# Two sets of gate tensors, row-half scores, more interleaving, and TensorE matmuls with unread results

### What is the reference?

```python
x = x + 0.5 * L0_ffn(layernorm(x))    # "s1": top-2 of 8 SwiGLU experts (F 176) + shared SwiGLU (704)
x = x + L0_attn(layernorm(x))         # "a": local attention, 16 heads of 128, rope, window 128
x = x + 0.5 * L0_ffn(layernorm(x))    # "s2": same weights
x = x + 0.5 * L1_ffn(layernorm(x))    # "d1": decoder
x = x + L1_attn(layernorm(x))         # "rg": gated recurrence
x = x + 0.5 * L1_ffn(layernorm(x))    # "d2": decoder, same weights

def L1_ffn(x):                        # sequences of 128 tokens
    h = x + attention(rmsnorm(x, ln1_w))        # "d1a": 32 heads of 64, 8 key/value heads, causal
    return h + moe(rmsnorm(h, ln2_w))           # "d1m": top-2 of 8, F 1024, relu(h w1) * (h w3) w2

def L1_attn(x):                       # R = 320
    h = silu(x @ w1.T + b1)
    h = conv1d(h, conv_w, dilation=2, taps=4) + conv_b
    r, i = sigmoid(wa h + ba), sigmoid(wx h + bx)
    log_a = -8 * r * softplus(lam)
    h = linear_scan(a=exp(log_a), b=sqrt(max(1 - exp(2 * log_a), 0)) * (i * h))
    return h @ w2.T + b2
```

### Which lines change?

The diff does several things at once. TensorE runs bfloat16 matmuls whose results nobody reads ahead of and behind every norm's turns, and in the decoder's mixtures behind the logits and the counts. The decoder attention's scores are twelve matmuls of 64 rows each instead of six of 128, with exponentials earlier in ScalarE's order. The SwiGLU mixtures' shared units are interleaved with the router, and the count comes after the fourth unit. The additions of the gathered results are divided: one part comes earlier, in the decoder on GpSimd. In the recurrence the gate tensors exist twice, weight splits are moved in time and between engines, the large load waits for the mixture's stores, the last block is split and multiplied by halves, and the next norm's statistics follow each addition.

```diff
+    def keep_busy(self, bank, count):
+
+        moving = self.ones16[:, :].unsqueeze(1).broadcast_to([P, BANK // P, P])
+        for _ in range(count):
+            self.nc.tensor.matmul(self.psum[:, bank, :], self.ident16[:, :], moving, start=True, stop=True)
...
+        c.keep_busy(3, 14 if self.measured_early else 34 if self.first is not None else 24)
         for t in range(NT):
             pe.wait_ge(self.xn_ready, self.turns * NT + t + 1)
...
+        c.keep_busy(5, 8)
...
-    LOGITS_BANK, COUNT_BANK = 4, 5
+    LOGITS_BANK, COUNT_BANK = 6, 7
...
         i.then_inc(self.logits_ready.sem, 1)
+        if not self.shared:
+            self.core.keep_busy(4, 36)
...
         i.then_inc(self.counted.sem, 1)
+        if not self.shared:
+            c.keep_busy(4, 112)
...
+        meanwhile()
...
-    def add_results(self, dve):
+    def add_results(self, dve, j):
         c, v = self.core, self.core.nc.vector
-        dve.wait_ge(*self.router.share_ready(1))
-        for k in range(2):
-            dve.wait_ge(*self.y_stored[k](16 * ((STEPS + 1 - k) // 2)))
-        for j in range(TOPK):
-            dve.wait_ge(*self.fetched[j](16 * NT))
-            for t in range(NT):
-                if j:
-                    dve.wait_ge(*self.added(t + 1))
-                v.scalar_tensor_tensor(c.x[:, t, :], self.back[j][:, t, :], self.router.share[:, j, t:t + 1],
-                                       c.x[:, t, :], ALU.mult, ALU.add).then_inc(self.added.sem, 1)
+        dve.wait_ge(*self.fetched[j](16 * NT))
+        for t in range(NT):
+            if j:
+                dve.wait_ge(*self.added(min(t + 1, self.FIRST_ADDS)))
+            v.scalar_tensor_tensor(c.x[:, t, :], self.back[j][:, t, :], self.router.share[:, j, t:t + 1],
+                                   c.x[:, t, :], ALU.mult, ALU.add).then_inc(self.added.sem, 1)
...
-    EARLY, LATE_TILES = 5, 2
+    EARLY, LATE_TILES = 4, 2
+    COUNT_AT = 3
...
-                if counting and j == 0:
+                if counting and j == self.COUNT_AT:
                     self.router.count(pe)
-                    pe.wait_ge(*self.router.slots_ready(1))
...
+        begun = [0]
+
+        def meanwhile():
+            j = begun[0]
+            hidden(self.units[0][j])
+            if j:
+                low(self.units[0][j - 1])
+            begun[0] += 1
+
+        self.router.vector(dve, self, meanwhile)
+        shared(self.units[0], begun[0])
...
+        late = self.units[1]
+        shared(late, 0, len(late))
+        dve.wait_ge(*self.router.share_ready(1))
+        self.add_results(dve, 0)
+        shared(late, len(late))
+        for k in range(2):
+            dve.wait_ge(*self.y_stored[k](16 * ((STEPS + 1 - k) // 2)))
+        self.add_results(dve, 1)
+        dve.wait_ge(*self.added(TOPK * NT))
         take(range(early, NT // 2), self.PAIRS * NT)
-        dve.wait_ge(*self.taken(NT // 2))
-        self.add_results(dve)
...
-            for b in range(2):
+            if not self.rope:
+                ge(pe, self.exp_ready, 2 * n)
+                for m in range(2):
+                    for x, y, first in (("hi", "lo", True), ("lo", "hi", False), ("hi", "hi", False)):
+                        for b in range(2):
+                            rows = slice(b * self.d, (b + 1) * self.d)
+                            q = {"hi": self.qkT.hi, "lo": self.qkT.lo}[x][rows, self.buffer(parity), m, u * P:(u + 1) * P]
+                            key = {"hi": self.kT.hi, "lo": self.kT.lo}[y][rows, self.buffer(parity), keys]
+                            nc.tensor.matmul(out[:, 2 * b + m, :], q, key, start=first and m == 0, stop=False,
+                                             skip_group_check=True)
+                for b in range(2):
+                    nc.tensor.matmul(out[:, 2 * b:2 * b + 2, k - P:k], c.ident16[:, :],
+                                     self.mask[:, L - P:L].unsqueeze(1).broadcast_to([P, 2, P]),
+                                     start=False, stop=True, skip_group_check=True).then_inc(self.s_ready, 1)
+            for b in range(2 if self.rope else 0):
                 ge(pe, self.exp_ready, 2 * n + b - 1)
-                if self.rope:
-                    for h in (2 * b, 2 * b + 1):
-                        product(nc, out[:, h, :], qkT[:, h, u * P:(u + 1) * P], qkT[:, self.pairs, keys], True, False)
-                        i = nc.tensor.matmul(out[:, h, :], c.ident16[:, :], self.mask[:, L - k:L],
-                                             start=False, stop=True)
-                else:
-                    product(nc, out[:, 2 * b:2 * b + 2, :], qkT[:, b, u * P:(u + 1) * P],
-                            self.kT[:, self.buffer(parity), :, keys], True, False)
-                    i = nc.tensor.matmul(out[:, 2 * b:2 * b + 2, k - P:k], c.ident16[:, :],
-                                         self.mask[:, L - P:L].unsqueeze(1).broadcast_to([P, 2, P]),
+                for h in (2 * b, 2 * b + 1):
+                    product(nc, out[:, h, :], qkT[:, h, u * P:(u + 1) * P], qkT[:, self.pairs, keys], True, False)
+                    i = nc.tensor.matmul(out[:, h, :], c.ident16[:, :], self.mask[:, L - k:L],
                                          start=False, stop=True)
                 i.then_inc(self.s_ready, 1)
...
+                if u < NT and not self.rope:
+                    exps(g, u)
...
+        back = self.back[0][:, :, :]
+        pool.wait_ge(*self.router.share_ready(1))
+        pool.wait_ge(*self.fetched[0](16 * NT))
+        g.tensor_tensor(back, back, self.router.share[:, 0, :].unsqueeze(2).broadcast_to([P, NT, C]),
+                        ALU.mult).then_inc(self.first_scaled.sem, 1)
+        pool.wait_ge(*self.first_scaled(1))
+        g.tensor_tensor(c.x[:, :, :], back, c.x[:, :, :], ALU.add).then_inc(self.added.sem, 1)
+        for k in range(2):
+            pool.wait_ge(*self.y_stored[k](16 * ((STEPS + 1 - k) // 2)))
...
+        r1, i1, a1 = (self.rest[:, j * T:(j + 1) * T] for j in range(3))
+        m1 = self.hf[:, :, :].rearrange("p s n -> p (s n)")
+        self.r, self.i, self.a, self.m = (r0, r1), (i0, i1), (a0, a1), (m0, m1)
...
+        for k in range(2):
+            sp.wait_ge(*self.prev.y_stored[k](16 * ((STEPS + 1 - k) // 2)))
         sp.dma_start(self.rest[:, :], w["turned"][:, self.AHEAD:]).then_inc(self.loaded, 16)
...
+    def split_ahead(self, pool):
+        pool.wait_ge(self.ahead_loaded, 16)
+        for n, (to, raw) in enumerate(self.parts(0)):
+            raw = raw.rearrange("p (k n) -> p k n", k=to.hi.shape[1])
+            round_part(self.core, to.hi[:, :, :], raw).then_inc(self.ahead_hi, 1)
+            pool.wait_ge(self.ahead_hi, n + 1)
+            self.core.nc.gpsimd.tensor_tensor(to.lo[:, :, :], raw, f32(to.hi[:, :, :]),
+                                              ALU.subtract).then_inc(self.wT_split[0], 1)
...
+        act.wait_ge(self.loaded, 16 * self.LOADS)
+        self.split_high(act, slice(0, 1))
...
-            ge(act, self.scanned, q)
-            for m, (to, bias) in enumerate(((self.r, 2), (self.i, 3))):
+            ge(act, self.scanned, q - 1)
+            for m, (to, bias) in enumerate(((self.r[q % 2], 2), (self.i[q % 2], 3))):
...
+        for half in range(2):
+            act.wait_ge(self.scanned, NR - 1 + half + 1)
+            cols = slice(half * BANK, (half + 1) * BANK)
+            a.activation(self.hp.hi[:, NR - 1, cols], self.states[:, (NR - 1) % 2, cols], ACT.Copy).then_inc(self.last_hi, 1)
...
+                if b == B - 1 or (q == NR - 1 and b == B // 2 - 1):
+                    i.then_inc(self.scanned, 1)
+        for half in range(2):
+            dve.wait_ge(self.last_hi, half + 1)
+            cols = slice(half * BANK, (half + 1) * BANK)
+            v.tensor_tensor(self.hp.lo[:, NR - 1, cols], self.states[:, (NR - 1) % 2, cols],
+                            f32(self.hp.hi[:, NR - 1, cols]), ALU.subtract).then_inc(self.last_split, 1)
...
+                self.next_norm.row_stats(t)
...
```

More of the change, by code:

```diff
@@ L804, in low, with shared @@
             r.then_inc(self.hT_split.sem, 1)
-        def shared(units, done=0):
-            for j in range(len(units) + 1):
-                if done <= j < len(units):
+        def shared(units, done=0, until=None):
+            for j in range(done, len(units) + 1 if until is None else until):
+                if j < len(units):
                     hidden(units[j])
@@ L895, in __init__ @@
             self.v_group = core.sb(name + "_v_group", [P, NT, d])
-            self.kT = core.split(name + "_kT", [P, self.buffers, 2, T])
+            self.kT = core.split(name + "_kT", [P, self.buffers, T])
         if rope:
@@ L1102, in score_view @@
         return self.core.psum[:, self.S_BANK:self.S_BANK + 2, :].rearrange("p s (m k) -> p (s m) k", k=L)[:, :, 0:k]
-    def k_halves(self):
-        return [(slice(s * self.d, (s + 1) * self.d), s) for s in range(2)]
     def tensor(self, pe):
@@ L1265, in k_parts @@
         tokens = self.chunk(m)[1]
```

(77 more changed lines are left out.)

56 lines of the change are left out of this document (28 added, 28 removed).

### What does the profiler show before the change?

How to read it: one execution, slowest core, us unless ns; L and a number is a source line. 1 busy time by engine, 2 the same in 40 slices (tenths; PEclk the granted TensorE clock), 3 DMA queues, 4 the chain that set the end, 5 groups by cost and what they waited for, 6 DMA issues and landing times.

```text
span 2114.8 us, 33769 instructions
## 1 busy us (share of the span) xinstructions
PE 1781.4 (84%) x10700; PEld 1519.5 (72%) x10700; DVE 1195.4 (57%) x2603; ACT 961.9 (45%) x2799; POOL 1101.8 (52%) x820
## 2 busy tenths in 40 slices
PE   3995899987968999997299993976999998459996
PEld 2895788877956777776288882755777777348886
DVE  5447788766465777776333336025677777623333
ACT  1352455542436777766033334053677776313332
POOL 7616554448145555643778722114556544486932
PEclk8998899987989999999599996987999999779998
DMA  7341000013320000010344422000000001234522
GB/s 225 98 141 48 13 26 11 22 28 115 121 66 13 26 13 12 18 40 21 112 162 147 165 61 62 0 1 13 21 13 13 25 5 40 66 129 135 181 69 75
DMA packets 111636, 134.97 MB, mean 64 GB/s; under 512 B 20113, under 2 KB 97425, under 8 KB 111249
## 3 DMA queue, kind: packets, MB, share of 16 engines
q1 hardware_dynamic: 86128, 98.35, 14.8%
q10 hardware_dynamic: 19232, 18.09, 2.6%
q0 software_dynamic: 6144, 16.79, 2.5%
HBM read 105.67 MB, written 27.53 MB: 63 GB/s over the span
## 4 chain that ended last, share of the span: by engine, by line
PE 57%; DVE 17%; ACT 13%; issue 6%; POOL 4%; DMA 1%; ACTq 1%; DVEq 0%; SPq 0%; POOLq 0%
PE psum L76 17%; PE psum L78 16%; PE psum L77 16%; ACT d2a_pr L1319 4%; ACT d1a_pr L1319 4%; PE psum L1562 2%; DVE d1a_pT_lo L1407 2%; POOL scattered L466 2%; DVE d2a_pT_lo L1407 2%; DVE x L492 1%; PE psum L1195 1%; DVE d2a_kT_lo L1363 1%; DVE d1a_kT_lo L1363 1%; ACT d2a_kT_hi L1291 1%; ACT d1a_kT_hi L1291 1%
## 5 line engine op out<-in xcount | busy, mean ns | idle before, releaser
L1070 POOL TENSOR_TENSOR d2a_pr<-d2a_pr,d2a_col 128x512 f32<-128x512 f32 x64 | 93.9, 1467 | 154.4 <-DVE d2a_col L1432 154.4
L1070 POOL TENSOR_TENSOR d1a_pr<-d1a_pr,d1a_col 128x512 f32<-128x512 f32 x64 | 93.9, 1466 | 154.4 <-DVE d1a_col L1432 154.4
L1319 ACT ACTIVATE d1a_pr<-psum,d1a_col 128x128 f32<-128x128 f32 (+1 forms) x256 | 104.1, 419 | 36.5 <-DVE d1a_col L1413 35.6
L1319 ACT ACTIVATE d2a_pr<-psum,d2a_col 128x128 f32<-128x128 f32 (+1 forms) x256 | 104.1, 419 | 36.5 <-DVE d2a_col L1413 35.6
L1667 DVE TENSOR_TENSOR d2m_hf<-psum,d2m_relu 128x512 f32<-128x512 f32 x46 | 31.8, 692 | 148.3 <-ACT d2m_relu L1613 148.3
L1667 DVE TENSOR_TENSOR d1m_hf<-psum,d1m_relu 128x512 f32<-128x512 f32 x46 | 31.8, 692 | 148.2 <-ACT d1m_relu L1613 148.2
L263 PE MATMUL psum<-ident,xn 128*128 128x128 f32 x128 | 32.0, 428 | 97.2 <-DVE xn L211 64.8
L1527 POOL TENSOR_TENSOR d2m_wts_lo<-raw,d2m_wts_hi 128x2048 fp32r<-128x2048 f32 x24 | 110.4, 4599 | 1.9
L1527 POOL TENSOR_TENSOR d1m_wts_lo<-raw,d1m_wts_hi 128x2048 fp32r<-128x2048 f32 x24 | 110.4, 4599 | 1.9
L1070 POOL TENSOR_TENSOR a_pr<-a_pr,a_col 128x512 f32<-128x512 f32 (+1 forms) x32 | 46.9, 1467 | 115.4 <-DVE a_col L1432 115.4
L263 PEld LDWEIGHTS psum<-ident,xn 128*128 128x128 f32 x128 | 23.3, 213 | 104.2 <-DVE xn L211 47.3
(11 more groups left out here) (551 smaller groups left out, 7224.5 us busy)
## 6 DMA issues: line engine op xcount, KB each, us to landing
raw<-in_L_ffn_w SPq DMA_DIRECT2D x48, 1024.0 KB
s_xg<-scattered SPq DMA_DIRECT2D x46, 128.0 KB, 2.3
mixed<-s_y SPq DMA_DIRECT2D x46, 128.0 KB, 1.7
raw<-in_L_ffn_wq SPq DMA_DIRECT2D x16, 256.0 KB, 3.0
raw<-in_L_ffn_wo SPq DMA_DIRECT2D x16, 256.0 KB, 2.7
d1m_xg<-scattered ACTq DMA_DIRECT2D x23, 128.0 KB, 2.1
mixed<-d1m_y ACTq DMA_DIRECT2D x23, 128.0 KB, 1.8
d2m_xg<-scattered ACTq DMA_DIRECT2D x23, 128.0 KB, 2.2
```

The costliest lines, as they stand in the source:

```text
L1070: gp.tensor_tensor(p, p, self.col[:, u % self.SLOTS, 3, :].unsqueeze(2).broadcast_to([P, HG, k]), ALU.mult).then_inc(self.p_ready, 1)
L1319: i = a.activation(self.pr[:, slot, h, 0:k], scores[:, h, :], ACT.Exp, scale=self.scale if self.rope else 1.0, bias=self.col[:, slot, 1, h ...
```

### What were the times without the change?

| | before |
|---|---|
| median of the runs | 2115.97 us |
| profiled execution, its time | 2116.98 us |
| profiled execution, span | 2114.8 us |
| mean granted TensorE clock | 0.923 |
| TensorE matmul busy | 1781.4 us (84%) |
| VectorE busy | 1195.4 us (57%) |
| ScalarE busy | 961.9 us (45%) |
| GpSimd busy | 1101.8 us (52%) |
| chain that ended last, by engine | PE 57%, DVE 17%, ACT 13%, issue 6%, POOL 4% |

### What happened to the run time?

New time over old: 1.0044, so close to no change.

The changed kernel takes 2126.88 us (median of 19 runs, 2121.48 to 2130.99); the kernel before took 2117.83 us beside it. The ratio is 1.0044, 95% interval 1.0036 to 1.0052: slower by 0.44%, where 2031 us was forecast. The profiled execution has a span of 2125.0 us. Here are the head of its page and its row of the granted clock.

A forecast was written before the change was run, and what follows sets the result against it. TensorE's own time was taken to bound the decoder attentions, with short chains on other engines idling it elsewhere. From 2114.8 us, gains 40 + 16 + 14 + 14 + 13 + 3 = 100, about 15 given back: 2031 us, range 1985 to 2075.

The forecast's parts named there:

- The step that failed: Decoder attentions: TensorE's own time bounds them, so shorter score matmuls gain 20 us per attention, 40 in all.
- Half-height scores: Decoder attentions' scores: twelve half-height matmuls per step overlap on two row halves, gaining 20 us per attention, 40 in all.
- The rival of the prediction: Row halves do not overlap, weight loads cost about 20 us per attention, routers are held back: 2135 us; slower, chance 0.04.
- The recurrence and its surroundings: Around the recurrence: later weight load, moved splits and shared additions gain 16 us; gates, early statistics and halves gain 14.
- two sets of gate tensors, halves and early statistics: In the recurrence: gates run under the scan, early statistics take away 2.72 us, last split by halves; 14 us together.
- The SwiGLU mixtures: Beside the routers: interleaving shared units fills much of TensorE's idle time, gaining 10 us in the second mixture, 4 in the first.
- The unread matmuls: Before norms' turns, logits and experts: a higher granted clock gains 16 us over all transitions, less 3 for delayed turns.
- The last additions: At the kernel's end: halving the last additions saves 3 us.

### Why was the prediction wrong?

It forecast 2031 us; the kernel took 2126.88 us, and the range of 1985 to 2075 us missed it by 52.

**The main cause.** The change moved ScalarE's exponentials ahead of its high split of the attention's output, and VectorE's reciprocals, which wait for the exponentials, ahead of its low split. That made ScalarE and VectorE take turns: exponentials 1.39 us, high split 0.80, then 3.14 us on VectorE up to the next maximum, 5.33 us in one step and 5.75 in the next, with no overlap between these pieces, where the high split had filled ScalarE's wait for the maxima and the low split had run beside the exponentials. ScalarE's idle time ahead of the exponentials grew from 36.5 to 122.3 us in one attention. With only this order put back on both engines the kernel took 2061.22 us, 66 us less; with ScalarE's alone 2083.38 us. With the attention's scores as before and only the new order kept it took 2156.37 us.

**The step that failed** is the first sentence of the prediction: TensorE's own time bounds the decoder attentions, so fewer score columns are time won, 20 us in each. It rested on TensorE's 24.03 busy us of 25. But already in the kernel before, TensorE set the pace in every second step only, where ScalarE waited 1.71 us for it ahead of the high split of the output. In the steps between, ScalarE waited 1.14 us for VectorE's maxima. Between 700 and 850 us the chain that ended last lay for 20.7% on the exponentials, for 11.4% on the low split of the probabilities and for 29% on TensorE's products. And the forecast gave no price to the move of the exponentials and reciprocals. Two steps took 10.40 us before, 11.08 after, and 9.88 with only the order put back: 0.60 us a step in the steady part, and 66 us over two attentions of 64 steps each, where 40 us were forecast for the shorter matmuls.

**Half-height scores**, matmuls of 64 rows instead of 128, were forecast at 20 us in each attention. They did shorten TensorE's work by about that much: twelve score matmuls and their masks took 1.05 us, where the six of full height took 1.66, in each of 32 steps, 19.5 us. With 256 keys two half-height matmuls start every 0.12 us, where one full-height matmul with twice the columns took 0.23; with 128 keys a pair takes 0.11 us and one full-height matmul with 256 columns took 0.12, so nothing is won. The Trainium skill says the first in "TensorE: Matmul & The Clock Gate", Part 3 on packing small matmuls: matmuls that fill only a part of the array's rows can be addressed to different tiles of it and run concurrently. The trace agrees in the steps with 256 keys, and the second fact bounds it.

But no run shows that this work was time of the kernel. With the new order, a step whose scores have 256 keys took 5.33 us with half height and 5.32 with full height: TensorE is not in the ring. With the old order an attention did take 12 us less with the new scores (362.0 against 374.5 us, 364.7 against 376.9), but those steps got longer, 5.14 against 4.99 us: the scores now wait for all exponentials and start 0.76 us later, and are only 0.61 shorter. The gain is in the other steps, 4.74 against 5.42 us, where the score matmuls are no shorter and the keys, no longer padded, are split in one instruction of 128 partitions instead of two of 64 (VectorE 0.42 instead of 0.86 us, ScalarE 0.39 instead of 0.77). The forecast did not price that split. This is read from the steps; no run changed the key split alone. The rival of the prediction, no overlap and dear weight loads, ended near the measured time with 2135 us, but it did not happen.

**The recurrence and its surroundings** were forecast at 30 us and brought 23. From the first expert product to the recurrence's norm it was 17.8 us less, but in the main not for the reason forecast. The forecast was that the large weight load no longer runs against the last store, which took 6.84 us. In the changed kernel the additions of the gathered results no longer wait for the last store at all: GpSimd starts them at 1275.68, the last expert's output is there only at 1288.28, and the norm's aggregation starts 1.8 us behind that output, where it started 20.3 us behind it before. Up to that output the expert steps took the same, 227.3 us against 226.5. What the later load is worth no run shows. Behind it the norm and the convolution took 85.8 us instead of 80.9. GpSimd now splits the first weights just then, in pieces of 5.57 and 6.92 us, and the norm's eight scalings on VectorE, 2.68 us before, took 15.61 us until GpSimd was through. The Trainium skill's "SBUF — State Buffer" states under Terms, of the port pair that VectorE and GpSimd share, that one of them holds it for a whole instruction while the other is fully blocked; the trace agrees, one of the scalings took 7.33 us and the shortest 0.40, though no run put these splits elsewhere. From the convolution's last eviction to the next norm, with two sets of gate tensors, halves and early statistics, it was 58.9 instead of 69.3 us, 10.4 where 14 were forecast.

**The SwiGLU mixtures** brought 1.0 and 1.8 us of the 14 forecast. TensorE's hole beside the second router was filled, 22.93 instead of 11.99 busy us in the stretch at 475 us. But the experts wait for scattered rows, and there the chain follows the router's slots and GpSimd's sixteen scatters, one every 1.27 us; TensorE idled later instead, busy for 15.87 of 25 us in the stretch from 500 us. In this second mixture the first expert's rows were turned 69.9 us behind the norm's aggregation instead of 75.5, and of these 5.6 us 1.8 were left at the mixture's end; no run shows where the rest went.

**The unread matmuls** were forecast at a gain of 13 us. Without them the kernel took 2125.99 us, the same. The clock did what was forecast, 0.92 instead of 0.68 over the decoder's router, but from the norm to the first expert product it brought 1.4 us: the chain there runs over VectorE's ranking and GpSimd's scatters. What they are worth with the old order in the attentions no run shows.

**The last additions** were forecast at a gain of 3 us and cost about one: GpSimd does its part in 3.61 and 4.50 us behind all sixteen gathers, and VectorE waits for it, where VectorE had done that part itself in 3.3 us.

### What carries over to other kernels?

The order of instructions on an engine of half load can matter more than the length of those on the busiest one: before a product is shortened, write down the ring of waits of one step with both orders and see which engines take turns in it. A busy share of 96% does not show that an engine sets the pace; a regular wait between two other engines, here 1.14 us in every second step, is a sign that it does not. A diff line that moves an instruction, with nothing else changed about it, has a price like any other, and here it was the largest. When a whole stage gets faster, look at its single steps before the gain is given to the part that was meant to bring it: here it lay in the steps that split the keys. A higher granted clock or a filled hole on TensorE is worth only what the chain has on TensorE at that place.

### What did the runs show that was not expected?

- Two matmuls of 64 rows in the two halves of the array, with 128 columns each, start every 0.11 us, nearly as far apart as a pair with 256 columns (0.12 us). What sets this spacing no run shows.
- The same keys take half the time to split when they lie on 128 partitions and not on 64 twice: 0.42 against 0.86 us on VectorE.
- The reciprocal's place has opposite worth under the two orders of ScalarE: with the exponentials early, an early reciprocal saves 26 us (2126.88 against 2153.35), with the exponentials late it costs 22 (2083.38 against 2061.22).
- 522 unread matmuls, 128.5 us of TensorE's busy time, changed the kernel's time by no measurable amount, in either direction.
